# Values brought to keys-on-partitions by a store and a strided load instead of transposes, and an attention product for two groups at once

**Trace summary.** How to read it: one execution, slowest core, us unless ns; L and a number is a source line. 1 busy time by engine, 2 the same in 40 slices (tenths; PEclk the granted TensorE clock), 3 DMA queues, 4 the chain that set the end, 5 groups by cost and what they waited for, 6 DMA issues and landing times.

```text
span 649.1 us, 15144 instructions
## 1 busy us (share of the span) xinstructions
PE 509.3 (78%) x4853; PEld 353.3 (54%) x4853; DVE 437.5 (67%) x1398; ACT 333.4 (51%) x917; POOL 273.1 (42%) x359
## 2 busy tenths in 40 slices
PE   0205996554756899898999999599998988999996
PEld 0204885443634666466656556365655675665653
DVE  7694999884795788655757866265786755686530
ACT  0303443151334778557557757244774764785552
POOL 4365566646562488603376701327690211121000
PEclk9967998776897979989999999888999999999899
DMA  7999766799886216203127301301640110010000
GB/s 132 150 397 381 228 201 171 229 392 418 291 291 198 68 44 199 81 18 113 57 65 210 124 9 52 115 14 54 188 137 24 46 55 1 26 51 3 17 18 32
DMA packets 56571, 85.99 MB, mean 132 GB/s; under 512 B 25491, under 2 KB 43651, under 8 KB 52904
## 3 DMA queue, kind: packets, MB, share of 16 engines
q0 software_dynamic: 14480, 48.52, 21.5%
q1 hardware_dynamic: 36064, 31.62, 16.3%
q10 hardware_dynamic: 5944, 4.84, 3.6%
HBM read 79.49 MB, written 30.49 MB: 169 GB/s over the span
## 4 chain that ended last, share of the span: by engine, by line
PE 46%; DVE 20%; DMA 12%; issue 11%; ACT 8%; POOL 1%; ACTq 1%; POOLq 0%; DVEq 0%; SPq 0%
PE bank L739 8%; PE bank L700 7%; PE bank L729 6%; PE bank L664 5%; DVE ring L1030 5%; PE bank L715 5%; DMA ring<-x_T 4%; PE bank L650 4%; PE bank L683 3%; ACT ring L1258 3%; PE bank L671 2%; PE bank L656 2%; PE bank L665 2%; DVE ring L892 2%; DVE ring L882 2%
## 5 line engine op out<-in xcount | busy, mean ns | idle before, releaser
L1030 DVE CUSTOM_DVE_ANT_0 ring<-bank,ring 128x176 f32<-128x176 f32 x256 | 120.4, 604 | 108.3 <-PE bank L700 102.1
L1258 ACT ACTIVATE ring<-ring 128x176 f32<-128x176 f32 x256 | 124.3, 490 | 90.2 <-DVE ring L1030 88.4
L534 POOL TENSOR_TENSOR ring<-mask_wide,cols 128x176 f32<-128x176 f32 x128 | 76.3, 601 | 169.1 <-DVE ring L1030 147.0
L739 PE MATMUL bank<-ring,arena 88*32 88x64 f32 x2048 | 93.6, 297 | 4.0 <-ACT ring L1268 2.3
L739 PEld LDWEIGHTS bank<-ring,arena 88*32 88x32 f32 x2048 | 75.9, 242 | 30.8 <-ACT ring L1268 15.5
L700 PE MATMUL bank<-arena,qT_ph 32*64 32x176 f32 x1024 | 70.9, 344 | 16.6 <-issue 7.3
L729 PE MATMUL bank<-ident,ring 128*88 128x128 f32 x512 | 83.4, 287 | 0.0
L1054 DVE TENSOR_SCALAR ring<-ring 128x176 f32<-128x176 f32 x256 | 77.4, 344 | 4.7
L1268 ACT ACTIVATE ring<-bank 88x512 f32<-88x512 f32 x128 | 76.6, 598 | 1.2 <-PE bank L729 1.1
L729 PEld LDWEIGHTS bank<-ident,ring 128*88 128x88 f32 x512 | 51.1, 125 | 31.5 <-DVE ring L1054 15.8
L509 POOL DMA_INDIRECT arena<-in_L_cond_v_blocks,slot_now x44 | 46.1, 1048 | 47.1 <-PE bank L715 38.4
(11 more groups left out here) (198 smaller groups left out, 811.2 us busy)
## 6 DMA issues: line engine op xcount, KB each, us to landing
block_rows<-arena POOLq DMA_DIRECT2D x3, 2048.0 KB, 9.1
arena<-block_rows POOLq DMA_DIRECT2D x3, 2048.0 KB, 12.3
x_T<-ring SPq DMA_DIRECT2D x16, 256.0 KB, 2.2
ring<-x_T SPq DMA_DIRECT2D x16, 256.0 KB, 4.9
q_T<-ring SPq DMA_DIRECT2D x16, 256.0 KB, 4.8
qT_ph<-q_T SPq DMA_DIRECT2D x8, 512.0 KB, 4.4
xT_ph<-x_T SPq DMA_DIRECT2D x8, 512.0 KB
out<-ring SPq DMA_DIRECT2D x32, 128.0 KB, 1.7
```

Of the source, the lines that this page charges most:

```text
L534: g.tensor_tensor(masks[b % 8], mask_wide[:, bass.ds(at, KEYS)], cols[:, 15:16].broadcast_to([P, KEYS]), op=ALU.add).then_inc(S["mask_read ...
L739: last = mm(bank[4][HD * g:HD * g + HD, (b % 8) * 64:(b % 8) * 64 + 64], vK[0:KC, c, :, b * G + g], pT[b % 2][0:KC, c * 256 + g * 64:c * 2 ...
L1030: v.tensor_tensor_reduce(out=shifted[b % 3][:, j, :], in0=bank[j][:, 0:KEYS], in1=masks[b % 8], scale=-1.0, scalar=3.0e38, op0=ALU.add, op ...
L1258: s_.activation(probs[b % PR][:, j, :], shifted[b % 3][:, j, :], ACT.Exp, scale=-1.0, bias=neg_max[:, 2 * b + j:2 * b + j + 1], accum_out= ...
```

**Timings so far.**

- median of three runs: 646.9 us
- profiled execution, its time / its span: 650.83 / 649.1 us
- granted TensorE clock, mean: 0.92
- TensorE matmul / weight load busy: 509.3 us (78%) / 353.3 us (54%)
- VectorE / ScalarE / GpSimd busy: 437.5 (67%) / 333.4 (51%) / 273.1 (42%) us
- chain that ended last: PE 46%, DVE 20%, DMA 12%, issue 11%, ACT 8%
- four stretches from 205 us on, about one per phase: PE busy: 104.84 of 115, 95.74 of 110, 102.10 of 110, 96.25 of 109 us

**Task.**

```python
q, k, v = projections of x           # 8 query heads, 4 key/value groups, 32 wide; q and k normed and rotated
k_blocks = k_blocks.at[blk, :, off, :].set(k); v_blocks = the same with v
scores = jnp.einsum('bghtd,bgsd->bghts', qg, k_all) * SCALE      # window of 128 keys
p = jax.nn.softmax(jnp.where(allowed, scores, -jnp.inf), axis=-1)
o = jnp.einsum('bghts,bgsd->bghtd', p, v_all)
return o @ Wo.T
```

**Patch.** Two transfers through memory in phases 1 to 3.

Phase 0 keeps its value transposes. For phases 1 to 3 the gathered values are written to memory as they are and read back with the keys on the partitions, in two halves of 16 batches; a run of one key of one (batch, group) is 32 floats, 128 bytes. In all phases the product with the values takes two groups as one 64-column weight against 128 columns of probabilities, of which the diagonal quarters are kept. The accumulator bank so holds 4 batches instead of 8, and is emptied by four copies of 32 partitions, two on VectorE and two on ScalarE. The gathers have semaphores for keys and values apart, and the values of the next phase are gathered first, two in a step.

```diff
+VLOAD_AT = (21, 3)
+        v_keys = dram("v_keys", [P, KEYS * HD])
+        v_keys_by_key = v_keys.rearrange("n (k d) -> k n d", d=HD)
-        vK = arena[:, 17408:25600].rearrange("p (c d n) -> p c d n", c=2, d=HD)
+        vK = arena[:, 17408:25600].rearrange("p (c n d) -> p c n d", c=2, d=HD)
+        def own_heads(b, g):
+            return (oT_ph[HD * g:HD * g + HD, :, (b - 3) * T:(b + 1) * T].rearrange("p h (b t) -> p b h t", b=4),
+                    bank[4][HD * g:HD * g + HD, :].rearrange("p (b g h t) -> p b g h t", b=4, g=2, h=GSZ)[:, :, g % 2])
 # SyncE, in a phase with a next one
-                    sp.wait_ge(S["s_done"], ph * PB + 16)
+                    sp.wait_ge(S["s_done"], ph * PB + 22)
                     load_q(ph + 1, 0)
+                    sp.wait_ge(S["v_merged_in"], 16 * RS * (ph + 2))
+                    sp.dma_start(v_keys, v_raw).then_inc(S["v_stored"], 16)
 # GpSimd: gathers of the next phase, original blocks (n = 0), then rewritten ones (n = 1)
-                        if 2 <= b < 2 + NG:
-                            gather(0, b - 2)
-                        if 2 + NG <= b < 2 + 2 * NG:
-                            gather(1, b - 2 - NG)
+                        for n, v0, k0 in ((0, 2, 14), (1, 8, 17)):
+                            for i in range(2 * (b - v0), min(2 * (b - v0) + 2, RS)):
+                                if i >= 0:
+                                    gather(n, 3 + i)
+                            if 0 <= b - k0 < 3:
+                                gather(n, b - k0)
 # TensorE
-                    if step < len(VTR):
+                    if not later and step < len(VTR):
                         # ... 8 x 4 value transposes in each of steps 0 and 1
+                        if later and b % 16 == 0:
+                            pe.wait_ge(S[f"v_half{b // 16}"], 64 * ph)
-                        if b % 8 == 0 and (later or b):
-                            pe.wait_ge(S["o_moved"], 4 * ph + b // 8)
+                        if b % 4 == 0 and (later or b):
+                            for half in range(2):
+                                pe.wait_ge(S[f"o_moved{half}"], 8 * ph + b // 4)
                         for c in range(2):
-                            for g in range(G):
-                                last = mm(bank[4][HD * g:HD * g + HD, (b % 8) * 64:(b % 8) * 64 + 64],
-                                          vK[0:KC, c, :, b * G + g], pT[b % 2][0:KC, c * 256 + g * 64:c * 256 + g * 64 + 64],
-                                          start=c == 0, stop=c == 1)
+                            for j in range(2):
+                                last = mm(bank[4][64 * j:64 * j + 64, (b % 4) * P:(b % 4) * P + P],
+                                          vK[0:KC, c, b * G + 2 * j:b * G + 2 * j + 2, :].rearrange("p g d -> p (g d)"),
+                                          pT[b % 2][0:KC, c * 256 + j * P:c * 256 + j * P + P], start=c == 0, stop=c == 1)
 # VectorE (ScalarE has the same lines with g in range(2, 4) and o_moved1)
-                    if b >= 0 and b % 8 == 7:
-                        v.tensor_copy(oT_ph[:, :, 256 * i8:256 * i8 + 256].rearrange("p h (b t) -> p b h t", b=8),
-                                      bank[4][:, :].rearrange("p (b h t) -> p b h t", b=8, h=GSZ)).then_inc(S["o_moved"], 1)
+                    if b >= 0 and b % 4 == 3:
+                        for g in range(2):
+                            last = v.tensor_copy(*own_heads(b, g))
+                        last.then_inc(S["o_moved0"], 1)
 # ScalarE
+            def load_values(half):
+                for c in range(2):
+                    for m in range(2):
+                        n0 = 64 * half + 32 * m
+                        act.dma_start(vK[0:KC, c, n0:n0 + 32, :], v_keys_by_key[c * KC:c * KC + KC, n0:n0 + 32, :]
+                                      ).then_inc(S[f"v_half{half}"], 16)
+                    if more and step == VLOAD_AT[0]:
+                        act.wait_ge(S["v_stored"], 16 * (ph + 1))
+                        act.wait_ge(S["av_done"], ph * PB + PB // 2)
+                        load_values(0)
+                    if later and step == VLOAD_AT[1]:
+                        act.wait_ge(S["av_done"], ph * PB)
+                        load_values(1)
```

More of the change, by code:

```diff
@@ L236, in build @@
             merged_k_out merged_v_out slots_out slots_back q_in0 q_in1 x1_unit0 x1_unit1
-            orig_in merged_in slots_now k_sorted0 k_sorted1 ktr_done ktr_moved0 ktr_moved1 vtr_done vtr_moved0
+            k_orig_in k_merged_in v_orig_in v_merged_in v_stored v_half0 v_half1 slots_now k_sorted0 k_sorted1 ktr_done ktr_moved0 ktr_moved1 vtr_done vtr_moved0
             vtr_moved1 mask_ready s_done shifted_done exp_done inv_done norm_done pt_done pt_moved av_done
-            o_moved y_done y_moved lo_done lo_moved x3_done x3_moved l3_done l3_moved out_done0 out_done1""".split()
+            o_moved0 o_moved1 y_done y_moved lo_done lo_moved x3_done x3_moved l3_done l3_moved out_done0 out_done1""".split()
         S = {n: sem(n) for n in names}
@@ L500, in gather @@
             def gather(n, i):
-                done = ("orig_in", "merged_in")[n]
                 if i < 3:
+                    done = ("k_orig_in", "k_merged_in")[n]
                     g.indirect_dma_start(k_raw[:, i].rearrange("p g o d -> p (g o d)"), None, (k_by_block, merged_k)[n],
@@ L506, in gather @@
                 else:
+                    done = ("v_orig_in", "v_merged_in")[n]
                     r = i - 3
@@ L517, in _ @@
                 gather(0, i)
-            pool.wait_ge(S["orig_in"], 16 * NG)
+            pool.wait_ge(S["k_orig_in"], 16 * 3)
+            pool.wait_ge(S["v_orig_in"], 16 * RS)
             pool.wait_ge(S["merged_k_out"], 16 * WS)
@@ L541, in phase @@
                                 pool.wait_ge(S[f"k_sorted{half}"], 3 * ph + 3)
+                                hold(pool)
+                            pool.wait_ge(S["v_merged_in"], 16 * RS * (ph + 1))
                             hold(pool)
@@ L546, in phase @@
                             hold(pool)
-                        if b == 5:
-                            pool.wait_ge(S["vtr_done"], 16 * ph + 16)
+                        if b == 2:
+                            if later:
+                                pool.wait_ge(S["v_stored"], 16 * ph)
+                            else:
+                                pool.wait_ge(S["vtr_done"], 16)
                             hold(pool)
-                        if 2 <= b < 2 + NG:
-                            gather(0, b - 2)
-                        if b == 2 + NG:
-                            pool.wait_ge(S["orig_in"], 16 * NG * (ph + 2))
+                        if b == 8:
+                            pool.wait_ge(S["v_orig_in"], 16 * RS * (ph + 2))
                             hold(pool)
-                        if 2 + NG <= b < 2 + 2 * NG:
-                            gather(1, b - 2 - NG)
+                        if b == 17:
+                            pool.wait_ge(S["k_orig_in"], 16 * 3 * (ph + 2))
+                            hold(pool)
+                        for n, v0, k0 in ((0, 2, 14), (1, 8, 17)):
[4 more added lines that the diff above has]
+                                gather(n, b - k0)
             phases(pool, phase)
@@ L644, in finish @@
                     if q == 0:
-                        pe.wait_ge(S["o_moved"], 2 * unit + 2)
+                        for j in range(2):
+                            pe.wait_ge(S[f"o_moved{j}"], 4 * unit + 4)
                         if not first:
@@ L686, in phase @@
             def phase(ph, later, more):
-                pe.wait_ge(S["merged_in"], 16 * (3 + RS) * (ph + 1))
+                if not later:
+                    pe.wait_ge(S["v_merged_in"], 16 * RS)
                 for half in range(2):
@@ L708, in phase @@
                             if n >= 3:
[L709 to L712, removed]
+                                pe.wait_ge(S[f"vtr_moved{(n - 3) % 2}"], (n - 3) // 2 + 1)
                             for d in range(4):
@@ L721, in phase @@
                         pe.wait_ge(S["norm_done"], 2 * (ph * PB + b + 1))
-                        if b >= 2:
+                        if later or b >= 2:
                             pe.wait_ge(S["pt_moved"], ph * PB + b - 1)
                         elif b == 0:
-                            pe.wait_ge(S["vtr_moved0"], 8 * ph + 8)
-                            pe.wait_ge(S["vtr_moved1"], 8 * ph + 8)
+                            pe.wait_ge(S["vtr_moved0"], 8)
+                            pe.wait_ge(S["vtr_moved1"], 8)
                         for c in range(2):
@@ L996, in sort_keys @@
                 if u == 0:
-                    dve.wait_ge(S["merged_in"], 16 * (3 + RS) * (ph + 1))
+                    dve.wait_ge(S["k_merged_in"], 16 * 3 * (ph + 1))
                 if u < 2 and later:
@@ L1037, in phase @@
                                 c, d4 = n // 8, n % 8
```

(26 more changed lines are left out.)

**Outcome.** The kernel now needs 10.5% more time.

The changed kernel took 717.8 us (median) against 649.0 us for the kernel before on the same chip: ratio 1.105, 95% interval 1.095 to 1.114. The profiled execution has a span of 717.9 us and a mean granted TensorE clock of 0.838 (before 649.1 us, 0.920).

The account below looks back on a forecast made before the run. TensorE was taken to carry the chain of waits in the phases. 647 - 20 (transposes) - 3 (contiguous weights) + 5 (accumulator copies) + 9 (store wait) + 3 (issues) = 641 us; predicted 640, 8 in 10 between 620 and 664.

Parts of the forecast that it names:

- The transposes leave the chain, 25 us, of which 20 count: Start of phases 1 to 3: value transposes leave TensorE's chain, about 25 us; pipeline fill remains, so 20 us saved.
- ScalarE stands some 8 us for the store, and TensorE's other work covers all but 3 us of it a phase: Step 21: ScalarE waits some 8 us for the 2.9 MB store's landing; charged 3 us a phase, 9 us in all.
- The issues cost 0.5 us each, 3 us in all: On ScalarE: eight issues of about 0.5 us each, adding 3 us in all.
- A half's load takes an estimated 33 us: Loading a half's values: 11,264 runs of 128 bytes, estimated 33 us, inside the 40 us or more each half has.
- The accumulator's copies cost 5 us: Accumulator emptied every 4 batches instead of 8, four small copies for one: 1 to 1.5 us a phase, 5 in all.
- The product with two groups at once costs the same; contiguous weights are worth 3 us: Product with the values: half as many instructions of twice the columns taken as equal; contiguous weights save perhaps 3 us.
- The way to the other side: ScalarE blocks while issuing, 665 us: Loads back up, ScalarE blocks issuing or product waits, about 8 us more in three phases: 665 us; slower by over 1%: 0.25.

**Why the prediction was wrong.**

The prediction was 640 us, 620 to 664, and faster; 717.8 us against 649.0 was measured.

The main cause is that the loads and the wait for the store stand in ScalarE's order. ScalarE does the exponential of every batch, and stood six times, 90.5 us in all: about 20 us in step 21 of each of phases 0 to 2 (store landing, then four issues), about 10 us in step 3 of each of phases 1 to 3 (four issues). This cost 45 us around step 21 and 23 us after step 3. With these waits and issues moved to SyncE, and the store released earlier, the ratio to the kernel before fell from 1.105 to 1.005, about 65 us; the earlier store alone brought it to 1.075. The profile that shows it is ScalarE's line in the changed kernel's waits (before an exponential), and below it TensorE's (before the product with the values, for the probabilities that ScalarE moves out of PSUM): us in total, times, longest.

```profile
ACT ring L1285 <- issue: 90.5, 6, 21.2
...
PE bank L763 <- ACT ring L1295: 61.1, 8, 15.5
```

Point by point:

- *The transposes leave the chain, 25 us, of which 20 count.* Right, and a little small: from the last batch of a phase to the next phase's first batch the three boundaries lost 8.2, 10.5 and 8.5 us, 27 us.
- *ScalarE stands some 8 us for the store, and TensorE's other work covers all but 3 us of it a phase.* This step failed. The 8 us were too few for 2.9 MB from the start, as the 2 MB that they were taken from had needed 9.1 us. The store landed in 10.8 to 12.3 us, the four issues held ScalarE for 10 us more, and the steps around it became 13.6 to 16.4 us longer in each of three phases. The y product did run in the gap, but then TensorE waited 14.5 us for probabilities that ScalarE had to move out of PSUM.
- *The issues cost 0.5 us each, 3 us in all.* This step failed too, by more than its price: there are 24 issues, not the eight that the sum counted, and an issue of 2,816 runs took a median of 3.1 us where one of 512 runs had taken 0.5. The shorter issue was measured on transfers with a fifth of the runs, and was carried over without them. With the same number of bytes in runs of 4 KB the median issue took 0.38 us and the ratio fell from 1.105 to 1.022.
- *A half's load takes an estimated 33 us.* Too long: about 14 us where nothing else moved, as the transfer row below shows; and neither half was late. The estimate guarded the product, which did not wait, and left the issuer out of account.
- *(not in the sum)* GpSimd's two gathers in a step. A mask came every 3.0 us where phase 0 needs one every 1.9 us, so VectorE waited, TensorE idled between short bursts and its granted clock was 0.68 from 210 to 280 us, where it had been 0.91 for the same batches (207 to 262 us). By itself the change back to one gather moved nothing (1.101 against 1.105), because ScalarE then stood longer, 107.6 us in place of 90.5; with the loads on SyncE it moved the ratio from 1.005 to 0.971, about 22 us. Not all of this is the pace of the masks: in that kernel with two gathers one mask wait of 11.4 us came from GpSimd's standing for key gathers that moved beside the early store, and the share of each was not separated.
- *The accumulator's copies cost 5 us.* They are seen in TensorE's waits, 9.3 us in all before the product (6.1 us for ScalarE's copies, 3.2 for VectorE's), against 0.7 us before. In the step time they are outweighed: batches 8 to 21 of the last phase, which has the copies but no gathers, took 28.1 us against 28.9 before.
- *The product with two groups at once costs the same; contiguous weights are worth 3 us.* The product took 0.66 us a batch at full clock against 0.73 for sixteen smaller matmuls, about 9 us over the 128 batches; so there is a gain, larger than the 3 us, where the steps wait for TensorE. How much is due to the contiguous weights and how much to the smaller number of matmuls was not separated. What was not counted is that phase 0's value copies now scatter their output and took 1.02 us instead of 0.69 on VectorE and 1.03 instead of 0.59 on ScalarE; phase 0's transposes took 11.5 us in place of 9.5, and its first batch came 2.9 us later.
- *The way to the other side: ScalarE blocks while issuing, 665 us.* The right mechanism at a third of its size, since its 8 us a phase stood for 20 and 10.

So the predicted gain was real: with both losses taken out the kernel took 634.0 us against 653.5, ratio 0.971, and the three boundaries between phases took 59 us together where they had taken 83. In the changed kernel it was spent on an engine that has no place for waiting.

This is the clock and busy time of the changed kernel before, in and after the standing of phase 0 (stretch, length, then busy us and instructions of TensorE, its weight loads, VectorE, ScalarE and GpSimd, granted clock, DMA share, GB/s):

```profile
210.00:280.00 70.00, 59.37 (x465) 35.99 (x464) 39.97 (x168) 42.82 (x125) 41.51 (x55) 0.68 0.31 90
280.00:302.00 22.00, 7.99 (x40) 3.11 (x39) 2.58 (x13) 0.99 (x5) 0.95 (x2) 0.66 0.88 199
302.00:338.00 36.00, 33.07 (x252) 20.47 (x252) 18.15 (x76) 24.09 (x68) 1.13 (x2) 0.88 0.20 40
```

In the 22 us in the middle TensorE is busy for 8.0 us and ScalarE for 1.0, while the DMA engines are at 0.88: the work of the core stops for a transfer and its issue. The clock was low before that stretch; within it it was 1.00 from 284 to 290 us and 0.51 from 290 to 302, when TensorE did nothing. How much of the 11 us lost in batches 8 to 21 of phase 0 is late masks and how much the clock was not separated.

**What to carry to other kernels.**

Count the runs of a transfer, and ask which engine issues it and what that engine is in the middle of: an issue of thousands of short runs, and a wait for a landing just before it, cost whatever the engine would have done, in order. An issue measured on few runs says nothing of one with five times as many. Moving the issue to another engine helps only as far as that engine has nothing urgent behind it: with the loads on SyncE and one gather in a step, the stores of finished rows stood behind the slow issues, and ScalarE waited 9.0 us for one. When an engine makes something that every step needs, count its work per step against the step after any reordering, and when a repair alone moves nothing, look for the larger wait that covers it.

**What the runs showed of the hardware.**

The issues of strided loads behind one another hold the engine that issues them. The first of the four took 0.32 us, the others 2.56, 3.65 and 3.91 us, about the pace at which the runs were moved (four loads in some 14 us); in all six groups of four the first took 0.29 to 0.32 us and the others 2.3 to 5.0. This looks like a queue that takes in the first transfer and then fills; its depth was not measured. On SyncE it was the same (median 3.5 us, longest 7.5), so it is no trait of ScalarE. The transfers from 278 to 335 us in the changed kernel, in 40 equal slices of 1.4 us (busy share of the DMA engines in tenths; GB/s):

```profile
DMA  6899998004999999999100000000200020008700
GB/s 132 203 479 474 411 411 354 32 0 72 119 99 100 99 90 100 104 110 104 14 6 0 0 11 0 0 0 0 92 0 0 0 92 11 0 22 151 285 3 0
```

With the engines equally busy, the store's long rows went at 350 to 480 GB/s (at first beside a 0.5 MB load of queries) and the load's 128-byte runs at about 100: 1.44 MB in some 14 us. Read as runs of 4 KB, the same 1.44 MB took some 9 us with the engines 0.58 busy. The Trainium skill, page DMA: Bandwidth & Descriptors, section Why small descriptors are slow (HBM only), says that each short descriptor carries fixed costs beside its data; by these rows the trace agrees in direction, and does not tell the costs apart. That the engine which issues them is held up meanwhile is what these runs add.

TensorE, after standing idle for 14.5 us, did the same product in 1.12 us that took 0.66 us before the gap; its granted clock was 0.50 over the following 8 us and 0.88 on the mean of the following 36.
